# Transposing the last four blocks of the first norm by DMA instead of TensorE and VectorE

**Profile.** The page is one execution under the profiler, slowest core; times in us unless marked ns, Lnnn a source line. Parts: engine busy times, 40 slices in busy tenths (PEclk is TensorE's granted clock), DMA queues, the critical chain, the costliest instruction groups (busy, mean ns, idle before and its releaser), DMA issues.

```text
span 1693.4 us, 28072 instructions; the slowest of 8 cores (1688.4 to 1693.4 us)
## 1 busy us (share of the span) xinstructions
PE 1673.4 (99%) x8991; PEld 845.4 (50%) x8991; DVE 1101.1 (65%) x1614; ACT 540.4 (32%) x796; POOL 507.5 (30%) x533
## 2 busy tenths in 40 slices
PE   8999999999999999999999999999999999999999
PEld 4468885444444444444444444444444444444444
DVE  5786645777786867788777676767676579651001
ACT  3532224444444444424324444443434310000000
POOL 2011015656565564620033333333333320000000
PEclk9999999999999999999999999999999999999999
DMA  9761314222333155298454444445444739389121
GB/s 225 253 100 56 83 51 113 43 42 67 51 76 51 26 90 86 63 187 233 140 100 90 85 93 83 92 83 93 82 93 82 137 67 179 115 149 190 60 75 50
DMA packets 43580, 170.87 MB, mean 101 GB/s; under 512 B 16176, under 2 KB 16432, under 8 KB 28464
## 3 DMA queue, kind: packets, MB, share of 16 engines
q0 software_dynamic: 14832, 118.53, 38.2%
q1 hardware_dynamic: 28464, 50.03, 9.2%
q10 hardware_dynamic: 144, 0.52, 0.1%
HBM read 245.65 MB, written 23.07 MB: 159 GB/s over the span
## 4 chain that ended last, share of the span: by engine, by line
PE 91%; DMA 5%; DVE 2%; issue 1%; DVEq 1%; ACT 0%; POOL 0%; ACTq 0%; POOLq 0%
PE PS L1060 26%; PE PS L729 19%; PE PS L1101 18%; PE PS L887 9%; PE PS L958 5%; PE PS L1007 4%; PE PS L928 4%; DMA xin<-xt 2%; PE PS L845 2%; DMA wo<-wo 2%; PE PS L847 2%; DVE bst L1329 1%; PE PS L1029 1%; PE PS L720 1%; DMA slab<-w 1%
## 5 line engine op out<-in xcount | busy, mean ns | idle before, releaser
L729 PE MATMUL PS<-lnx,wqk 128*128 128x512 bf16 x1536 | 361.9, 379 | 0.0
L1101 PE MATMUL PS<-w2s,arena 128*128 128x512 bf16 x1408 | 304.4, 379 | 0.0
L729 PEld LDWEIGHTS PS<-lnx,wqk 128*128 128x128 bf16 x1536 | 148.7, 98 | 163.4
L1101 PEld LDWEIGHTS PS<-w2s,arena 128*128 128x128 bf16 x1408 | 137.8, 98 | 166.3 <-issue 0.6
L1197 ACT ACTIVATE eb<-PS 128x1024 bf16<-128x1024 f32 x192 | 153.8, 809 | 74.4 <-DVE PS L1496 50.3
L651 POOL TENSOR_TENSOR sqacc<-sqacc,sq 128x512 f32<-128x512 f32 x86 | 112.3, 1306 | 170.6 <-ACT sq L1242 161.9
L591 POOL TENSOR_TENSOR csum<-csum,eb 128x512 f32<-128x512 f32 (+3 forms) x112 | 115.9, 1035 | 115.4 <-ACT eb L1197 111.4
L1602 DVE TENSOR_TENSOR arena<-PS,rt 128x512 bf16<-128x512 f32 x88 | 60.8, 691 | 135.7 <-ACT rt L1251 92.8
L1717 DVE SCALAR_TENSOR_TENSOR ot<-PS,cols,ot 128x512 f32<-128x512 f32 x32 | 24.0, 751 | 179.7 <-PE PS L1101 179.7
L1060 PE MATMUL PS<-xs,slab 128*128 128x512 bf16 x608 | 137.4, 379 | 0.0
L1060 PE MATMUL PS<-xqfm,ws 128*128 128x512 bf16 x608 | 137.4, 379 | 0.0
(11 more groups left out here) (180 smaller groups left out, 2358.7 us busy)
## 6 DMA issues: line engine op xcount, KB each, us to landing
slab<-w POOLq DMA_DIRECT2D x44, 1024.0 KB, 8.8
w2s<-w POOLq DMA_DIRECT2D x16, 1408.0 KB, 21.3
wqk<-wqk POOLq DMA_DIRECT2D x16, 1024.0 KB, 10.4
xin<-xt POOLq DMA_DIRECT2D x15, 1024.0 KB, 28.7
wo<-wo POOLq DMA_DIRECT2D x4, 2048.0 KB, 16.7
x1s<-xt SPq DMA_DIRECT2D x8, 1024.0 KB, 5.8
x1sp<-x1s SPq DMA_DIRECT2D x8, 1024.0 KB, 4.8
ot<-x1sp SPq DMA_DIRECT2D x32, 256.0 KB, 7.8
```

The source lines that it names most:

```text
L729: ins = t.matmul(bank(pb), wqk[a % 2][:, w0 + c * 128:w0 + c * 128 + 128], lnx[:, c * T + b * 512:c * T + b * 512 + 512], start=(c == 0), ...
L1101: ins = t.matmul(bank(b), arena[:, f * TQ + hf * 512 + j * 128:f * TQ + hf * 512 + j * 128 + 128], w2s[slot][:, (f % 11) * 512:(f % 11) * ...
```

**Starting point.**

- time, median of 3 runs: 1698.88 us (1695.17 to 1900.34)
- the profiled execution's own time: 1695.01 us
- its span, slowest core (all: 1688.4 to 1693.4 us): 1693.4 us
- TensorE matmul busy: 1673.4 us (99%)
- VectorE busy: 1101.1 us (65%)
- ScalarE busy: 540.4 us (32%)
- GpSimd busy: 507.5 us (30%)
- TensorE in the chain that ended last: 91% of the span
- granted TensorE clock, cores: 0.999 to 1.000
- DMA, mean over the span: 101 GB/s

**Computes.**

```python
def _layernorm(x, axis=-1, eps=1e-5):
    m = jnp.mean(x, axis=axis, keepdims=True)
    v = jnp.var(x, axis=axis, keepdims=True)
    return (x - m) / jnp.sqrt(v + eps)
...
        q = (x @ Wq).reshape(B, T, H, Dh)
        k = (x @ Wk).reshape(B, T, H, Dh)
        v = (x @ Wv).reshape(B, T, H, Dh)
        scores = jnp.einsum('bthd,bshd->bhts', q, k)
        mask = jnp.tril(jnp.ones((T, T), dtype=scores.dtype))
        scores = scores * mask
        attn = jax.nn.softmax(scores / T ** 0.5, axis=-1)
        out = jnp.einsum('bhts,bshd->bthd', attn, v).reshape(B, T, H * Dh)
        return out @ Wo
...
    x = x + _L0_attn_ref(_layernorm(x, axis=-1), L0_attn_Wq, L0_attn_Wk, L0_attn_Wv, L0_attn_Wo)
    x = x + _L0_ffn_ref(_layernorm(x, axis=-1), L0_ffn_w13, L0_ffn_w2, L0_ffn_norm_w)
```

**Modification.** For blocks 12 to 15 the queue of SyncE issues one DMA transpose per block, from the buffer of normalised rows straight into `lnx`, as soon as ScalarE has written the rows. TensorE's transposes and VectorE's copies of these blocks are gone. A block's projection waits for its DMA, and so does the next use of the row buffer, and the token forms of the Strassen products that read these blocks.

```diff
--- before.py
+++ after.py
@@ -73,6 +73,8 @@
 WO_SCALE = [7, 9] + WO_DONE[2:]
 
 XBAR = NQB - 2
+
+PET = NB - 4
 
 
 def last_index(kind, a):
@@ -391,6 +393,7 @@
     p_z = sem("p_z")
     p_wo = sem("p_wo")
     p_t2 = sem("p_t2")
+    d_t1 = [sem(f"d_t1{i}") for i in range(NB - PET)]
     d_t2 = [sem(f"d_t2{i}") for i in range(4)]
 
     def t2_sem(tc):
@@ -473,6 +476,10 @@
         sy.dma_start(identf[:], id_d[:]).then_inc(d_const, 16)
         sy.dma_start(masks[:], mask_d[:]).then_inc(d_const, 16)
         sy.dma_start(nw[:], nw_d[:]).then_inc(d_const, 16)
+        for b in range(PET, NB):
+            sy.wait_ge(a_xh, b + 1)
+            sy.dma_start_transpose(lnx4[:, :, b * 128:b * 128 + 128], xhat[b % 2][:]
+                                   ).then_inc(d_t1[b - PET], 16)
 
         for n in range(NSV):
             for r, kind in ((1, "T"), (0, "R")):
@@ -713,8 +720,10 @@
                 t.wait_ge(a_pj, CLEARED[TILES[n - 4]])
             if kind == "V":
                 for c in range(DC):
-                    if c % 8 == 0:
+                    if b < PET and c % 8 == 0:
                         t.wait_ge(v_ev, 2 * b + 1 + c // 8)
+                    elif b >= PET and c == 0:
+                        t.wait_ge(d_t1[b - PET], 16)
                     if c % 4 == 0:
                         t.wait_ge(d_wv0[c // 4], 16)
                     ins = t.matmul(bank(pb), lnx[:, c * T + b * 128:c * T + b * 128 + 128],
@@ -818,7 +827,7 @@
             for x in segment:
                 for _u in project(n):
                     units -= 1
-                    if units == 5 and b + 1 < NB:
+                    if units == 5 and b + 1 < PET:
                         transposes1(b + 1)
                 n += 1
 
@@ -852,7 +861,7 @@
             w = v_weights(n)
             if m == 1:
                 if n == 0:
-                    t.wait_ge(v_ev, 2 * NB)
+                    t.wait_ge(v_ev, 2 * PET)
                     t.matmul(bank(v_bank("T", 0)), onesb[:], cntb[:, 0:512], start=True, stop=True)
                 elif n == 1:
                     t.wait_ge(a_pj, NPRE)
@@ -1138,7 +1147,9 @@
                 s.wait_ge(v_stat, b + 1)
                 s.activation(sd[b % 2], mv[b % 2][:, 1:2], AF.Sqrt, bias=epsc[:]).then_inc(a_sd, 1)
                 s.wait_ge(v_rs, b + 1)
-                if b >= 2:
+                if b >= PET + 2:
+                    s.wait_ge(d_t1[b - 2 - PET], 16)
+                elif b >= 2:
                     s.wait_ge(p_t, 2 * b - 2)
                 s.activation(xhat[b % 2][:], xin[b % 8][:], AF.Identity, bias=nmr[b % 2],
                              scale=rstd[b % 2]).then_inc(a_xh, 1)
@@ -1368,10 +1379,13 @@
 
         def token_form(m, n):
             a, b, op = TOKEN_FORM[m]
+            if VROWS[n] == 3:
+                for x in d_t1:
+                    v.wait_ge(x, 16)
             if n >= 2:
                 v.wait_ge(p_v, VM[(m, n - 2)])
             elif m == 7:
-                v.wait_ge(p_t, 2 * (NB - 1 + n))
+                v.wait_ge(d_t1[2 + n], 16)
             v.tensor_tensor(as_quarter(form_of(m, n)[:]), quarter(a, n), quarter(b, n),
                             op=op).then_inc(v_tok, 1)
 
@@ -1403,12 +1417,11 @@
             if b == NB - 3:
                 token_form(1, 0)
                 token_form(5, 0)
-            if b >= 1 and b not in (SIDE, SIDE + 1):
+            if b - 1 in range(PET) and b not in (SIDE, SIDE + 1):
                 evac_t1(b - 1)
 
         v_sum1(0)
         token_form(2, 0)
-        evac_t1(NB - 1)
         v_sums67(0)
         v_sums34(0)
         v.wait_ge(d_const, 48)
```

**Effect.** The kernel now needs 2.8% more time.

The changed kernel took 1742.12 us (median of 6, 1739.77 to 1746.21) where the kernel before took 1695.27 us on the same chip: 1.0278 times as long, 95% interval 1.0267 to 1.0289, so about 47 us slower.

The account below looks back on a forecast made before the run. TensorE was taken to bound this stretch, dense to the end. About 3 us lost, with at most 4.2 us of saving included, plus 1 to 2 us for sharing with the weight load, gave 1698.9 + 4 = 1703 us, range 1696 to 1711.

Parts of the forecast that it names:

- the other loss that was forecast: Projections of blocks 12 to 15: late rows and buffers end block 15's near 114 us against 111.2, about 3 us lost, saving included.
- either side may slip by a few microseconds more: Same stretch: four transposes share the DMA engines with the next stage's weights, arriving at 104.4 us; 1 to 2 us added.
- The 7.0 to 8.7 us per transpose: Issue to landing of a same-shape DMA transpose later in this kernel, taken as the latency for blocks 12 to 15.
- Up to 4.2 us saved on TensorE: Blocks 12 to 15: sixteen small transposes per block leave TensorE, at most 1.06 us each block.
- two row buffers released by the landing instead of the transpose: Blocks 14 and 15: rows wait for earlier DMA landings, so they land at 105.2 and near 110.4 us.
- not before block 15 alone: VectorE's copies of blocks 12 to 15 were claimed not the last wait, except about 0.38 us before block 15.

**Why the prediction was wrong.**

The forecast was 1703 us, 1696 to 1711; the kernel took 1742.12. The size was wrong by about a factor of ten. The side was right only through the term that was mis-sized: the other loss that was forecast, about 3 us of waiting for rows and their buffers, did not come.

- **The cause.** The transposes of blocks 12 and 13 ran beside the 2 MB load of the next stage's weights, which GpSimd issues at the same event, the end of block 12's normalised rows. On core 6, the slowest, the two transposes took 52.7 and 49.6 us and the load 51.8 us, where a transpose alone took 4.2 us and the load alone 17.0. TensorE stood 47.27 us. Shown by one edit: with the load held until the transposes had landed, all four landed in 4.2 to 5.8 us and the kernel took 1712.62 us. With the load at its place but cut into four, so that its packets were 4 KB instead of 16 KB, it took 1714.96 us. The kernel before took 1695.31 us on the chip of these two.
- **The step that failed** is "either side may slip by a few microseconds more. I add 1 to 2 us". The collision was seen and priced as sharing: each side would pay for the bytes of the other. It was worse than taking turns: load and two transposes one after the other would need about 17 + 2 x 4.2 = 25 us, and side by side they needed 54.5, from the first issue to the last transpose's landing. Where 1 to 2 us were added, TensorE waited 47.27. With the load cut into four the same three needed 27.6 us on core 6, about what turns would take, and cut into 16 only 20.6.
- **Where the price came from.** The 7.0 to 8.7 us per transpose were read in the second norm, in a stretch in which the DMA engines were busy too. But there every load and store came from SyncE, and so stood in the transposes' own queue. The DMA queues of the kernel before, 763 to 820 us:

```profile
DMA packets 11843, 13.15 MB, mean 231 GB/s; under 512 B 10560, under 2 KB 10560, under 8 KB 10560
...
q1 hardware_dynamic: 11840, 13.11, 82.6%
q8 instruction: 2, 0.03, 0.3%
q14 instruction: 1, 0.01, 0.0%
```

- GpSimd's queue (q0) has no packet in it. That stretch shows nothing of two queues side by side, and its price was used where there were two.
- **The rest of the chain.** Up to 4.2 us saved on TensorE, two row buffers released by the landing instead of the transpose, about 3 us lost net: this mechanism is there but was priced too high. With the load held, a transpose landed in 4.2 to 5.8 us instead of 7.4, and its issue held SyncE's queue for 1.3 to 2.0 us instead of 5.2. TensorE waited 0.23 + 2.26 + 1.60 us for blocks 13 to 15 and finished the projections near 109.8 us against 111.2. Without the collision the change would have gained a microsecond or so in this stretch, not lost three. VectorE's copies, now gone, had also been the last wait before block 14 (0.33 us), not before block 15 alone.
- **The base.** The forecast started from 1698.9 us, the median of three runs, one of which took 1900.34; six runs had a median of 1695.27. So 3.6 us of the 1703 were no cost of the change, which was put at 4 us and came to 46.9.
- **The clock** added a little that was not forecast. The granted clock was 1.00 while TensorE ran, up to 92 us; over the wait it fell to 0.50, which is 1.2 GHz, and from 146 us on it was 1.00 again:

```profile
80.00:87.00 7.00, 6.37 (x41) 3.29 (x42) 6.37 (x14) 5.01 (x5) 0.00 (x0) 1.00 0.00 0
87.00:139.00 52.00, 5.15 (x24) 2.16 (x22) 9.42 (x19) 3.76 (x5) 0.53 (x1) 0.60 1.21 53
139.00:146.00 7.00, 6.53 (x19) 2.45 (x20) 0.00 (x0) 2.27 (x2) 0.00 (x0) 0.58 0.64 130
146.00:158.00 12.00, 10.67 (x51) 4.92 (x51) 11.10 (x13) 4.21 (x6) 0.00 (x0) 1.00 0.24 45
```

- These are stretches of the changed kernel (us, length, busy time of TensorE, its weight loads, VectorE, ScalarE, GpSimd, granted clock, DMA share, GB/s). Three projections ran in 13.16 us where 48 matmuls at full speed take about 10.4 (16 of them end 3.45 us after they start, the overlap left out): some 2.8 us. The sum closes: 47.3 + 2.8 + 1.3 us, less 3.6 us of transposes gone (four of 0.9) and 1.3 us of small waits and gaps before, is 46.5, against 46.4 in the span.

The Trainium skill, page "Advanced Engine Details and Errata", section "X-Bar Transpose (TRN2)", says that transpose DMAs are as fast as regular ones. This case does not bear that out: a transpose alone moved 204 to 219 GB/s in the middle of its run, with the DMA engines at least nine tenths busy, where the load of x in the kernel before moved 335 GB/s (45 to 70 us, 97% of the engines' time), and beside a load on another queue a transpose took up to 54.8 us; the measurement decides. The Trainium skill, page "DMA: Bandwidth & Descriptors", section "Queues, rings and completion order", says that each engine takes turns between the queues it has work for, a packet at a time. That packets of the other queue are waited for fits the longest landings here: 54.8 us beside 16 KB packets, 24.9 beside 4 KB, 17.4 beside 1 KB.

Open: why both sides lose more than the bytes cost. Plain turns of one packet each would have let the load through after a few rounds, as its 144 packets are nine to each of 16 engines if they are spread evenly, and a transpose's 2080 are 130. But the load was held as long as the transposes, and no run here shows what held it. Open too: whether the length of a packet or the number of loads matters, as the runs with the load cut into pieces changed both.

**What to carry to other kernels.**

Before moving a transpose to DMA, list what else the DMA engines have to do from its issue to its landing, and from which queue; a load on another queue that is released by the same event will be there every time. A transpose's price must be read from a stretch with the same neighbours. If they can't be parted, a load in shorter pieces does less harm (1714.96 us with four pieces instead of 1742.12). Here parting them by delay cost 14.8 us of waiting for the weights, more than the 3.6 us that the change takes off TensorE. None of the changed kernels run here was as fast as the kernel before.

**What the runs showed of the hardware that was not expected.**

- A 128x2048 bfloat16 DMA transpose from SBUF to SBUF landed in 4.2 us alone, up to 54.8 us beside a 2 MB load with 16 KB packets from GpSimd's queue, 33.8 us (core 6 of its run) beside one without cast, and up to 15.1 us beside the end of a load of x. The load suffered alike: 51.8 us instead of 17.0.
- The issue of a transpose can hold its queue: block 13's took 47.50 us of SyncE, from 91.41 us on, where block 15's took 1.92:

```profile
91.41 47.50 SPq L481 DMA_TRANSPOSE lnx<-xhat  x1
...
149.42 1.92 SPq L481 DMA_TRANSPOSE lnx<-xhat  x1
```

- Cutting a load of 2 MB into 16, 0.5 to 0.7 us of GpSimd each, took the longest landing from 52.7 to 15.8 us on core 6, with the same bytes moved.
